# Two adaLN layers on one core: where nine pairs of expert weights are loaded

### What is the reference?

```python
probs = softmax(x @ gate_w.T); w, sel = top_k(probs, 8); w = w / w.sum(-1)
eid, tok = sel.reshape(-1), repeat(arange(T), 8)
xin = zeros((64, 65, 256)).at[eid, slot].set(x[tok])      # rows scattered to experts
inp = xin[:, :64]
h = silu(einsum('ech,ehi->eci', inp, wg)) * einsum('ech,ehi->eci', inp, wu)   # i = 96
out = einsum('eci,eih->ech', h, wd)
y = zeros((T, 256)).at[tok].add(out_pad[eid, slot] * weight)   # rows gathered back
```

### Which lines change?

Before, 13 pairs (0 to 12) are loaded ahead of the first codes, each behind a tile's step of the scan. In the change only pairs 0, 1 and 2 are. SyncE then waits until all 64 scatters have landed and issues pairs 3 to 11 in one go, then the first chunk of codes. Pair 12 is issued in the loop over groups, at g = 0, behind chunks 1 and 2 of the codes.

```diff
-            for q, tile, early in ((0, 1, True), (1, 2, True), (2, 2, True), (3, 3, True), (6, 3, True), (12, 4, True), (4, 1, False),
-                                   (5, 2, False), (7, 4, False), (8, 5, False), (9, 6, False), (10, 7, False)):
-                sp.wait_ge(st_mm if early else yT_mm, tile)
+            for q, tile in ((0, 1), (1, 2), (2, 2)):
+                sp.wait_ge(st_mm, tile)
                 load_pair(q)
             sp.wait_ge(yT_mm, T)
-            load_pair(11)
+            sp.wait_ge(scattered, 16 * T * TOPK)
+            for q in range(3, NS - 1):
+                load_pair(q)
             for n in range(NEARLY):
                 load_codes(n)
             n = NEARLY
...
                 for q in (2 * g + NS - 1, 2 * g + NS):
-                    if NS <= q < E // 2:
+                    if NS - 1 <= q < E // 2:
                         load_pair(q)
```

### Where does the old version spend its time?

One profiled execution on the slowest core, in us unless ns is written; L12 is line 12 of the kernel. 1 busy time (PEld: TensorE's weight loads), 2 busy tenths in 40 slices (PEclk: granted clock), 3 DMA queues, 4 the chain that ended last, 5 costly groups with the idle time before them and its releaser, 6 DMA issues.

```text
span 777.0 us, 9069 instructions
## 1 busy us (share of the span) xinstructions
PE 592.3 (76%) x3013; PEld 436.5 (56%) x3028; DVE 464.1 (60%) x973; ACT 290.3 (37%) x911; POOL 267.4 (34%) x305
## 2 busy tenths in 40 slices
PE   2996997765047555665658889898897799998996
PEld 0553775544034333452536656666566578887885
DVE  5637464543784353336686888978866456655444
ACT  2644452331134222322256565564565421111110
POOL 1227325456742120176643535420110325620000
PEclk8899999877568776885689999999999999999999
DMA  8600244223139988731202303120000000000000
GB/s 314 254 1 0 92 134 160 84 83 91 27 117 283 289 266 256 278 89 54 74 20 35 47 9 55 32 24 0 1 2 1 0 1 1 1 0 28 1 1 27
DMA packets 26734, 62.80 MB, mean 81 GB/s; under 512 B 5827, under 2 KB 9201, under 8 KB 26112
## 3 DMA queue, kind: packets, MB, share of 16 engines
q1 hardware_dynamic: 17984, 41.23, 16.6%
q0 software_dynamic: 8704, 21.00, 10.3%
HBM read 48.56 MB, written 17.83 MB: 85 GB/s over the span
## 4 chain that ended last, share of the span: by engine, by line
PE 44%; DVE 21%; issue 9%; ACT 8%; DMA 8%; POOL 4%; another core or an unknown queue 3%; SPq 3%; POOLq 0%; DVEq 0%; ACTq 0%
PE bank L1098 39%; POOL arena L412 2%; DMA arena<-in_usc 2%; ACT arena L612 2%; DVE arena L1048 2%; DVE arena L1007 2%; PE bank L1330 2%; DMA arena<-in_dsc 2%; PE bank L1448 1%; POOL expert_in L385 1%; DVE arena L962 1%; DMA arena<-in_gsc 1%; ACT arena L630 1%; SPq L300 1%
## 5 line engine op out<-in xcount | busy, mean ns | idle before, releaser
L1098 PE MATMUL bank<-arena 128*128 128x256 f32 (+10 forms) x1769 | 387.9, 402 | 35.0 <-DMA arena<-in_wmod 8.6
L1098 PEld LDWEIGHTS bank<-arena 128*128 128x128 f32 (+4 forms) x1784 | 257.1, 192 | 127.6 <-issue 81.8
L385 POOL DMA_INDIRECT expert_in<-arena x64 | 64.8, 1012 | 69.0 <-DVE arena L851 51.6
L412 POOL DMA_INDIRECT arena<-expert_out,arena x64 | 75.9, 1187 | 18.8 <-issue 18.3
L710 ACT ACTIVATE arena<-bank 128x512 f32<-128x512 f32 x32 | 19.1, 598 | 114.0 <-PE bank L1098 114.0
L1079 DVE TENSOR_TENSOR arena<-arena,bank 128x512 f32<-128x512 f32 x32 | 22.0, 687 | 57.7 <-ACT arena L710 57.7
L612 ACT ACTIVATE arena<-bank,arena 128x128 f32<-128x128 f32 x128 | 45.2, 383 | 26.0 <-DVE arena L1000 26.0
L1098 PE MATMUL bank<-h_hi,gu_hi 128*128 128x512 f32 x128 | 51.5, 403 | 0.5 <-ACT arena L713 0.5
L1098 PE MATMUL bank<-h_low,gu_hi 128*128 128x512 f32 x128 | 51.0, 399 | 0.0
L1098 PE MATMUL bank<-h_hi,low 128*128 128x512 f32 x128 | 50.6, 395 | 0.0
L438 POOL TENSOR_TENSOR low<-arena,gu_hi 128x128 fp32r<-128x128 f32 x64 | 29.7, 494 | 60.4 <-DVE dn_hi L1011 60.4
(11 more groups left out here) (198 smaller groups left out, 1003.1 us busy)
## 6 DMA issues: line engine op xcount, KB each, us to landing
arena<-in_wgu SPq DMA_DIRECT2D x32, 384.0 KB, 5.5
arena<-in_wd SPq DMA_DIRECT2D x32, 192.0 KB, 10.4
expert_in<-arena SPq DMA_DIRECT2D x1, 4096.0 KB, 24.1
arena<-expert_in POOLq DMA_DIRECT2D x16, 256.0 KB, 8.1
expert_out<-arena POOLq DMA_DIRECT2D x16, 256.0 KB, 7.5
arena<-in_w SPq DMA_DIRECT2D x1, 2048.0 KB, 9.4
arena<-in_wmod SPq DMA_DIRECT2D x1, 1536.0 KB, 15.7
arena<-in_w_in SPq DMA_DIRECT2D x1, 1288.0 KB, 9.0
```

The lines of the kernel that those rows point to most:

```text
L385: pool.indirect_dma_start(xin, bass.IndirectOffsetOnAxis(scatter8[:, t, k:k + 1], 0), h[:, t, :], None, bounds_check=SLOTS - 1, oob_is_err ...
L412: pool.indirect_dma_start(gath[t % 2][:, k, :], None, yex, bass.IndirectOffsetOnAxis(gather8[:, t, k:k + 1], 0), bounds_check=SLOTS - 1, o ...
L1098: return pe.matmul(o, lhsT, rhs, start=start, stop=stop, **kw)
```

### How long did it take before?

| | before |
|---|---|
| time, median of 3 runs (lowest, highest) | 776.67 us (772.86, 778.44) |
| profiled execution, its own time | 778.89 us |
| span of the profile | 777.0 us |
| busy: PE, DVE, ACT, POOL | 76%, 60%, 37%, 34% |
| mean granted clock of TensorE | 0.879 |
| DMA of gate and up weights (`in_wgu`) | 32 of 384 KB |
| DMA of down weights (`in_wd`) | 32 of 192 KB |
| row loads (`arena<-expert_in`) | 16 of 256 KB |
| one half chunk decoded on VectorE (229.73 to 231.68 us) | 1.95 us |

### Faster or slower?

The edit cost 3.5% of the run time.

| | before | after |
|---|---|---|
| time, median of 10 runs each (lowest, highest) | 775.91 us (769.67, 778.44) | 804.1 us (796.01, 809.45) |
| after over before, 95% interval | | 1.0352 (1.0305 to 1.0398) |
| span of the profile | 777.0 us | 800.1 us |
| loads behind the scatters start | | 218.96 us |
| chunk 0 decoded (chunk 2 goes out) | 225.89 us | 250.05 us |

The change made the kernel slower by 3.5%. One of the ten runs of after, 809.45 us, was in a slower state; it is in the median and left out of the interval. The spans of the two profiled executions are 23.1 us apart, and the table says when that came about: chunk 0 is decoded 24.2 us later, and the last store still goes out 24.5 us later. A line number of after is one higher than before from the vector engine's part on (L386 scatters, L393 loads rows, L403 stores them).

What follows compares the result with a forecast made beforehand. The prediction took the expert groups after the scatters to be bound by the loads. Codes queued behind nine pairs cost 20 to 22 us and pair 12 2 us, summed as +22.5 us to 799 us, range 789 to 806.

Steps and rivals of the forecast that it cites:

- The scatters gain nothing: Scatters before the expert groups: GpSimd issues one every 1.28 us, so rows are complete at about 218.7 us as before.
- The queue ahead of chunk 0: Loads behind the scatters: 6.9 MB take 21 to 23 us, so the first codes are there at 242 to 244 us.
- 4 us to decode: VectorE before group 0: decoding the first chunk takes about 4 us, done at 246 to 248 us, 20 to 22 us later.
- 2 us more for pair 12: Loads among the expert groups: the tenth pair, 0.59 MB, now shares the full stretch and adds 2 us.
- Nothing later takes it back: After the delayed groups: everything behind moves along without slack, since gathers follow the last stored group; sum +22.5 us.
- The way to no change: First groups and tail: codes served beside pairs, moved bytes fit idle DMA time, stays at 777 us; within 1% chance 0.05.

### Why was the prediction right, and where its terms were off?

The main cause: SyncE's loads started only when the last scatter had landed, at 218.96 us, and nine pairs stood in its queue ahead of the first chunk of codes. That chunk landed at 246.07 us and was decoded at 250.05 us, against 225.89 us before. VectorE decodes it ahead of the first group of experts, so the first group was done 24.8 us late, and the store of the last of the 16 groups still went out 24.5 us late. With the wait for the scatters taken out, and nothing else, the kernel was back at 776.13 us (0.9969 of the kernel before, 0.9939 to 1.0), with chunk 0 decoded at 224.87 us.

- **The scatters gain nothing: right.** The prediction read that GpSimd's issue sets their pace. A scatter took 1,012 ns on average before, 1,024 ns with the loads moved away, and 1,016 ns with the same nine pairs issued without the wait, with DMA full from 190 to 210 us beside the scatters. The scatters took no harm from the loads, so moving the loads freed nothing.
- **The queue ahead of chunk 0: right, slightly short.** Nine pairs, four row loads and the first chunk, 6.9 MB at 299 to 331 GB/s and 2 us to land, were to have the codes there at 242 to 244 us; they came at 246.07 us. The mis-sized term is the 6.9 MB. By the windows of the changed kernel 276 GB/s moved from 218.96 to 246.07 us, which is 7.5 MB: the second chunk of codes (0.5 MB, issued at 231.19 us right behind the first) and a fifth row load (0.26 MB) shared the stretch and were left out of the sum. The rate was near the lower of the two, 295 GB/s from 222 to 244 us, with DMA 1.04 busy.
- **4 us to decode: right.** 246.09 to 250.02 us is 3.9 us, and the first group waited for it.
- **2 us more for pair 12, a tenth pair that moved into the later stretch: wrong.** The delay was 24.2 us when chunk 0 was decoded and 24.5 us at the last store, so nothing of that size was added. This term and the short one before it nearly cancel, which is luck: 22.5 us were predicted, and the spans of the two profiled executions are 23.1 us apart.
- **Nothing later takes it back: right but for 2 us.** The first gather starts at 355.67 us instead of 330.50 us, 25.2 us later, and the span ends 23.1 us later.
- **The way to no change, codes served beside the pairs and the moved bytes hidden in idle DMA time: not taken.** With three pairs behind the scatters instead of nine, 2.4 MB that would have fitted into the idle time, the kernel still took 1.77% more (792.04 us), as chunk 0 was decoded 12.3 us late. With the first two chunks of codes ahead of the wait and the nine pairs behind it the kernel took 790.24 us. So the order ahead of chunk 0 makes about half of the loss by itself. In the other half the next load of codes, chunk 2, stood behind the same pairs: VectorE waited 15.86 us for it, until 249.64 us, and DMA was 0.97 busy or more from 217 to 280 us. How much of that half is the order and how much the 5.9 MB moved behind the scatters stays open. With all 13 pairs early and only the codes behind the scatters, the kernel took 784.56 us, 6.1 us more than the kernel before, and there TensorE waited last for row loads and not for chunk 0.

The Trainium skill says under "Queues, rings and completion order" of "DMA: Bandwidth & Descriptors" that each DMA engine consumes the descriptors of one issuing queue in ring order and takes turns between queues. The trace agrees: in the changed kernel the codes issued at 228.13 and 230.41 us behind nine pairs landed at 246.07 us, and with three pairs ahead of them, issued at 222.54 and 223.06 us, they landed at 234.22 us. GpSimd's row loads, issued from 219.16 us on beside the nine pairs, reached TensorE at 225.07 and 226.48 us, ahead of the codes.

The median of after is 28.2 us above that of before, 5.7 us more than the 22.5 us forecast, while the spans of the two profiled executions are 23.1 us apart. The profiled execution of before (778.89 us) lay 3.0 us above its median, and that of after (802.14 us) 2.0 us below its own, so the profiles show a difference some 5 us smaller than the medians.

### What carries over to other kernels?

Before a load is moved, read what bounds the work that it is said to disturb: here scatters issued by GpSimd one every 1.28 us took no longer with the DMA engines full beside them (1,016 ns each, against 1,012 ns). Then follow the load's own queue: what is issued behind it moves too, and a small transfer at its end may be the one that an engine working in program order waits for, as 0.5 MB of codes was here. Idle DMA time ahead of a stretch bound by loads is worth using: the change that left it empty cost 28.2 us, and 11.8 us with the first two chunks of codes issued ahead of it.

### What was not expected of the hardware?

Loads that share the DMA engines delay each other even when little is in flight. With all 13 pairs early and only two chunks of codes (1 MB) issued beside the four row loads (1 MB), the scales of chunk 0, issued at 219.56 us, were there at 226.5 us, 7 us later. The second of the row loads, issued at 220.22 us, landed at 227.84 us; in the kernel before it was there by 223.47 us. DMA was 0.90 busy from 220 to 228 us and moved 232 GB/s, against 295 GB/s at 1.04 busy when the nine pairs moved. Why the rate was lower was not tried.

A long queue shows at the issuing engine: behind the nine pairs SyncE's issue of one load of codes took 2.23 us, against 0.34 us when nothing had been issued for 16 us.
